# Four graph layers on one core: the second layer in a new order, with one group of lag between scores and value products

## The chip, the cores and the metric

The kernel runs on one core of a Trainium2 chip. The metric is device time in microseconds (us). Five engines work side by side, each through its own list of instructions, and meet only at semaphores: TensorE (PE in the profile), VectorE (DVE), ScalarE (ACT), GpSimd (POOL) and SyncE (SP), which issues the DMAs. A wait in front of an instruction holds everything behind it on the same engine.

## What is computed

`x` holds 64 graphs of 128 nodes with 256 features, `adj` one 128x128 adjacency for all. Four layers follow one another, each with a layer norm and a ReLU in front and a residual behind. The change touches the second:

```
h = relu(layernorm(x))
q = h @ Wq + bq;  k = h @ Wk + bk;  v = h @ Wv + bv          # 8 heads of 32
scores = q @ k.T / sqrt(32) + (1 - adj) * -1e9               # per graph and head
attn = softmax(scores)                                       # over the 128 keys
x = x + (attn @ v) @ Wo + bo
```

The first layer (`l0`) is a normalised bilinear product, the third (`l2`) a graph attention over the same adjacency, the fourth (`l3`) a product with the normalised adjacency and one weight.

## The kernel before

`x` stays in on-chip memory (`xs`) for the whole run. Each layer goes through G = 16 groups of 4 graphs; a group has two halves, called pairs, of PB = 2 graphs, numbered p = 2g + half, so the second layer has NP = 32 pairs. Each engine's program is written out by hand with its own `l1(g, ...)` and its own semaphore waits, so the order of the code is the order of the work.

For a group in the second layer TensorE does: `project_qk` (line 334, 24 matmuls of 512 columns, for q into banks 0 and 1 of the accumulation memory `ps`, for k into 2 and 3), `scores` of a pair (line 350, 16 matmuls of 32 rows by 128 columns, each two records in the trace), `turn_p` (line 363, four transposes of 128x128 that turn the probabilities of one graph and half of the heads), `apply_p` (line 374, probabilities times values), `project_o` (the output projection, line 241 with `o_hi`, `o_lo`), `v1` (the values, line 241 with `v_hi`, `v_lo`, 24 matmuls of 256 columns) and `turn` (line 256, eight transposes of the next group's normalised `xn`). Matrices are split into a high and a low part, so each projection is three products.

VectorE adds the mask (`wstage<-ps,maskb`, line 665) and takes the row maximum (line 670) of each graph of a pair, 1024 elements per partition each. GpSimd subtracts the maximum (`shift_scores`, line 1099). ScalarE takes the exponential (line 889), VectorE sums (line 675) and inverts (line 680), and GpSimd multiplies (`scale_probs`, line 1106). Then TensorE turns the probabilities, ScalarE copies them to `pr_t` (line 884) and TensorE multiplies them with `vals`. ScalarE copies the result's high part `o_hi` (line 895), VectorE makes its low part `o_lo` (line 684), TensorE projects it, and VectorE adds the projection to `xs` (`add1`, line 690).

Beside that every group prepares the next one: VectorE makes layer norm statistics (`stats`, lines 554 to 561), GpSimd the reciprocal deviation (`rstd_part`, lines 1046 to 1054), ScalarE `xn` (line 836), `h_t` (line 842) out of banks 0 and 1, and `h_hi` (line 846); GpSimd makes `h_lo = h_t - h_hi` (line 1058) and adds the output bias to `xs` (`add_row`, line 1062).

TensorE goes through a group so: project q and k, scores of the first pair, `attend(1, 2g-1)`, which turns and applies the probabilities of the pair before, the transposes of `xn`, v1, scores of the second pair, `attend(0, 2g)`. A pair's probabilities are thus used behind the scores of the next pair. `attend` weaves its parts together, since `pr_t` has two homes: turn 0, turn 1, half of `project_o`, apply 0, turn 2, apply 1, turn 3, the other half, apply 2, apply 3. Behind the last group the third layer starts with `project2(0)` (line 241 with `w_hi`, `w_lo`), and then come `attend` of the last pair, `spread_s2`, the last `project_o`, `turn` and `project2(1)`.

Of the kernel before, what the change touches and what calls it, by code (L numbers as in the profile page):

```python
# [12 lines left out]
def four_layer_graph_kernel(nc, x, adj, L0_gnn_Wq, L0_gnn_Wk, L0_gnn_Wv,  # L13
# [19 lines left out]
    PB = 2  # L33
# [8 lines left out]
    with ctx:  # L42
# [182 lines left out]
        def _(pe):  # L225
# [128 lines left out]
            def attend(half, p, project):  # L354


                def turn_p(j):
                    b2, f = divmod(j, C)
                    pe.wait_ge(S("prob_ready"), 2 * p + b2 + 1)
                    if j >= 2:  # L360
                        pe.wait_ge(S("pt_ready"), 4 * p + j - 1)
# [4 lines left out]
                def apply_p(j):
                    b2, f = divmod(j, C)
                    pe.wait_ge(S("pt_ready"), 4 * p + j + 1)
                    if j == 0 and not (isinstance(p, int) and p == 0):
                        pe.wait_ge(S("o_lo_ready"), p)  # L370
                    o = f * PB * N + b2 * N
                    for r in range(R):
                        v_cols = slice(f * P + r * HD, f * P + (r + 1) * HD)
                        m = pe.matmul(ps[r * HD:(r + 1) * HD, 6, o:o + N], vals[:, 0, 2 * half + b2, v_cols],
                                      pr_t[:, j % 2, r, :], start=True, stop=True)
                    return m

                turn_p(0)
                turn_p(1)
                if project:  # L380
                    project_o(p - 1, 0)
                apply_p(0)
                turn_p(2)
                apply_p(1)
                turn_p(3)
                if project:
                    project_o(p - 1, 1)
                apply_p(2)
                apply_p(3).then_inc(S("pv_done"), 1)

            def project_o(p, b2):

                if b2 == 0:
                    pe.wait_ge(S("o_lo_ready"), p + 1)
                    if not (isinstance(p, int) and p == 0):
                        pe.wait_ge(S("fin1"), p)
                m = proj_n(half_bank(7, b2), (o_hi, o_lo), nodes(b2), o1_hi, o1_lo)
# [8 lines left out]
            def l1(g, first):  # L406
# [11 lines left out]
                if first:  # L418
                    v1()
# [768 lines left out]
```

## Time and profile before

| | us |
|---|---|
| time of three runs, median (lowest to highest) | 828.34 (828.24 to 829.95) |
| the profiled execution, its own time | 829.58 |
| its span in the profile | 827.8 |
| TensorE (matmul) busy | 739.7 |
| VectorE busy | 654.3 |
| GpSimd busy | 542.6 |
| ScalarE busy | 530.8 |

The second layer takes 208.6 to 579.5 us of the span. In it GpSimd is busy nine tenths or more of each slice, and TensorE too; before and behind it GpSimd is far from busy. Busy times of TensorE include the depth of its pipeline: a matmul's record reaches over the start of the next, so what a block costs is read from start to start.

### The profile page before, as it was taken

The page shows a single profiled execution, that of the slowest core. Times are in us where ns is not written, and L with a number is a line of the kernel's source. Part 1 is how long each engine was busy: PE and PEld are TensorE (multiplying, and loading weights), DVE is VectorE, ACT ScalarE, POOL GpSimd, SP SyncE. Part 2 cuts the span into 40 slices and gives each one's busy share as a digit, 9 for nine tenths or more (in the row PEclk, how much of TensorE's full clock was granted, in tenths as well). Part 3 has the DMA queues.
Part 4 walks back from the last instruction along what each step waited for, and adds up shares of the span by engine and source line. Part 5 has one row for each costly group of instructions (what it writes and reads, how often), then busy time and mean ns, then how long its engine had stood idle before and what let it go on. Part 6 is the DMA issues. An engine that isn't in the chain of part 4 may idle for free.

```text
span 827.8 us, 18850 instructions
## 1 busy us (share of the span) xinstructions
PE 739.7 (89%) x6545; PEld 637.1 (77%) x6545; DVE 654.3 (79%) x1293; ACT 530.8 (64%) x870; POOL 542.6 (66%) x496
## 2 busy tenths in 40 slices
PE   5999999999699999999999999999687778877997
PEld 4888888888577777778777777877576667666997
DVE  4666667767878889888888888888589999977884
ACT  2655544555476776767767776777577777755662
POOL 1632323232499999999999999999545555546983
PEclk9999999999999999999999999999999999999999
DMA  6441000000000000000000000000000000001333
GB/s 221 150 132 45 0 0 0 0 0 0 1 2 0 0 0 1 0 0 0 0 0 0 0 0 0 0 0 0 0 1 0 0 0 0 0 1 51 116 113 127
DMA packets 20913, 19.94 MB, mean 24 GB/s; under 512 B 1696, under 2 KB 20768, under 8 KB 20896
## 3 DMA queue, kind: packets, MB, share of 16 engines
q1 hardware_dynamic: 20896, 19.73, 7.3%
q8 instruction: 8, 0.13, 0.1%
q14 instruction: 9, 0.07, 0.0%
HBM read 11.34 MB, written 8.39 MB: 24 GB/s over the span
## 4 chain that ended last, share of the span: by engine, by line
POOL 34%; issue 28%; PE 15%; DVE 15%; ACT 5%; POOLq 1%; DMA 1%; DVEq 0%; SPq 0%; ACTq 0%
POOL pr L1106 11%; PE ps L241 7%; POOL pr L1099 7%; POOL rstd L1051 4%; POOL h_lo L1058 4%; POOL xs L1062 4%; DVE sums L675 2%; PE ps L510 2%; ACT pr L889 2%; DVE st L554 2%; DVE xs L753 2%; DVE h_lo L732 2%; PE ps L334 1%; PE ps L459 1%; DVE xs L759 1%
## 5 line engine op out<-in xcount | busy, mean ns | idle before, releaser
L1099 POOL TENSOR_TENSOR pr<-wstage,mx 128x1024 f32<-128x1024 f32 x64 | 121.5, 1898 | 22.8 <-DVE mx L670 20.3
L1106 POOL TENSOR_TENSOR pr<-pr,rinv 128x1024 f32<-128x1024 f32 x64 | 120.7, 1897 | 15.5 <-DVE rinv L680 15.5
L665 DVE TENSOR_TENSOR wstage<-ps,maskb 128x1024 f32<-128x1024 f32 x64 | 77.5, 1211 | 36.2 <-PE ps L350 36.2
L836 ACT ACTIVATE xn<-xs,nmr,rstd 128x256 f32 (+1 forms) x192 | 99.4, 592 | 7.5 <-POOL nmr L1054 7.5
L884 ACT ACTIVATE pr_t<-ps 128x512 f32<-128x512 f32 x128 | 72.7, 593 | 46.1 <-PE ps L363 46.1
L675 DVE TENSOR_REDUCE sums<-pr 128x8 f32<-128x1024 f32 x64 | 78.0, 1219 | 20.8 <-ACT pr L889 20.8
L554 DVE BATCH_NORM_STATS2 st<-xs 128x6 f32 (+1 forms) x256 | 89.4, 411 | 5.1 <-DMA xs<-in_x_dram 4.2
L889 ACT ACTIVATE pr<-pr 128x1024 f32<-128x1024 f32 x64 | 67.9, 1062 | 39.1 <-POOL pr L1099 39.0
L1046 POOL TENSOR_TENSOR veps<-mv,eps_c 128x4 f32<-128x4 f32 x64 | 25.5, 399 | 97.1 <-DVE mv L561 97.1
L363 PE MATMUL ps<-ident,pr 128*128 128x128 f32 x512 | 79.3, 289 | 8.3 <-POOL pr L1106 6.9
L670 DVE TENSOR_REDUCE mx<-wstage 128x8 f32<-128x1024 f32 x64 | 78.1, 1220 | 2.2
L363 PEld LDWEIGHTS ps<-ident,pr 128*128 128x128 f32 x512 | 56.1, 144 | 26.3 <-issue 20.7
L1083 POOL TENSOR_TENSOR rnrm<-nrm,expo 128x4 f32<-128x4 f32 x16 | 31.6, 1977 | 66.5 <-DVE nrm L633 66.5
L1051 POOL TENSOR_TENSOR rstd<-veps,expo 128x4 f32<-128x4 f32 x64 | 66.0, 1031 | 0.0
L241 PE MATMUL ps<-v_hi,h_hi 128*128 128x256 f32 x256 | 55.2, 297 | 8.7 <-DVE xs L640 8.7
L241 PE MATMUL ps<-w_hi,h_hi 128*128 128x258 f32 (+1 forms) x192 | 41.2, 297 | 21.1 <-DVE h_lo L732 20.9
L256 PE MATMUL ps<-ident,xn 128*128 128x128 f32 x384 | 51.0, 276 | 0.7 <-DVE wstage L665 0.7
L241 PEld LDWEIGHTS ps<-w_hi,h_hi 128*128 128x128 f32 x192 | 30.8, 197 | 26.7 <-issue 26.3
L350 PE MATMUL ps<-buf_b,buf_a 32*128 32x128 f32 x1024 | 45.2, 288 | 6.7 <-ACT buf_b L906 5.6
L241 PE MATMUL ps<-v_lo,h_hi 128*128 128x256 f32 x256 | 51.1, 281 | 0.0
L241 PE MATMUL ps<-v_hi,h_lo 128*128 128x256 f32 x256 | 51.0, 280 | 0.0
L241 PEld LDWEIGHTS ps<-v_hi,h_hi 128*128 128x128 f32 x256 | 39.1, 189 | 15.2 <-DVE xs L640 14.8
(154 smaller groups left out, 2071.1 us busy)
## 6 DMA issues: line engine op xcount, KB each, us to landing
xs<-in_x_dram SPq DMA_DIRECT2D x16, 512.0 KB, 3.6
out_dram<-xs SPq DMA_DIRECT2D x15, 512.0 KB, 3.0
out_dram<-xs SPq DMA_DIRECT2D x2, 256.0 KB, 2.2
wq<-in_L_gnn_Wq_dram SPq DMA_DIRECT2D x1, 256.0 KB, 3.6
wk<-in_L_gnn_Wk_dram SPq DMA_DIRECT2D x1, 256.0 KB, 4.3
wv<-in_L_gnn_Wv_dram SPq DMA_DIRECT2D x1, 256.0 KB, 4.0
w_o<-in_L_gnn_Wo_dram SPq DMA_DIRECT2D x1, 256.0 KB, 5.5
wstage<-in_L_gnn_Wq_dram SPq DMA_DIRECT2D x1, 256.0 KB, 5.7
```

Source lines behind the costliest of these rows:

```text
L241: m = pe.matmul(o, h[:, c, cols], w[:, c, :], start=(i == 0 and c == 0), stop=(i == 2 and c == C - 1), skip_group_check=True)
L363: m = pe.transpose(ps[:, 4 + f, nodes(r)], pr[:, half, b2, r, f, :], ident[:])
L554: i = dve.bn_stats(st[:, b, :], xg(g, b, 1))
L665: dve.tensor_tensor(sc[:, b2], ps[:, 0:R, b2 * C * N:(b2 + 1) * C * N].rearrange("p r (f n) -> p r f n", f=C), maskb[:].unsqueeze(1).unsqu ...
L670: dve.tensor_reduce(mx[:, b2, :], sc[:, b2].rearrange("p r f n -> p (r f) n"), AX_X, ALU.max).then_inc(S("max_ready"), 1)
L675: dve.tensor_reduce(sums[:, b2], pr[:, half, b2].rearrange("p r f n -> p (r f) n"), AX_X, ALU.add)\
L836: i = act.activation(xn[:, b, :], xg(g, b, 1), ACT.Identity, bias=nmr[:, 0, b:b + 1], scale=rstd[:, 0, b:b + 1])
L884: act.activation(flat(pr_t[:, j % 2]), ps[:, 4 + j % C, :], ACT.Copy).then_inc(S("pt_ready"), 1)
L889: act.activation(t, t, ACT.Exp).then_inc(S("exp_ready"), 1)
L1051: pool.tensor_tensor(rstd[:, slot], veps[:], expo[:], ALU.pow).then_inc(rstd_done, 1)
L1099: pool.tensor_tensor(pr[:, half, b2].rearrange("p r f n -> p (r f) n"), sc[:, b2].rearrange("p r f n -> p (r f) n"), bcol(mx[:, b2, :], N) ...
L1106: pool.tensor_tensor(t, t, bcol(rinv[:, b2, :], N), ALU.mult).then_inc(S("prob_ready"), 1)
```

## The change

**TensorE.** In group g the scores of both pairs of g are taken, and the probabilities of both pairs of group g-1 are turned and applied: pair 2g-2 around the first scores, pair 2g-1 around the transposes of `xn`. `turn_p` now turns one graph (eight transposes), `apply_p` does a whole pair, and `project_o` a whole pair in one piece, one pair later than before. `v1` stands behind the second scores. The projections go k, q, k, q, and the wait for the first layer's end (`fin0`) stands ahead of all four, where in group 0 it stood between q and k. Behind the last group both of its pairs are left to do, where one was.

**Buffers.** `pr_t` has four homes of 128x512, one for each quarter of a pair, and `sums` and `rinv` have a set for each pair of a group.

**VectorE.** `stats` moves to the head of the group, both masks of the first pair come ahead of its maxima, the sums of both pairs come at the end, and `lo_1` (the same subtraction as `lo_part`) makes `h_lo`, behind the last mask and ahead of the last maximum.

**ScalarE.** The group begins with k, q, k, q; the exponentials of the second pair end it, behind `xn` of the group after next and the copy of the values (`take_v`), which now waits for the last `apply_p` of the same turn of the loop.

**GpSimd.** `lo_part` is gone. The order is `rstd_part`, two shifts, `add_row`, two shifts, four scalings; before it was shifts, scalings, `h_lo`, shifts, `rstd_part`, scalings, `add_row`.

```diff
-        pr_t = sb("pr_t", [P, 2, R, N])
+        pr_t = sb("pr_t", [P, PB * C, R, N])
...
+            def project_qk(g):
+                if not (isinstance(g, int) and g == 0):
+                    pe.wait_ge(S("masked"), 4 * g)
+                pe.wait_ge(hi_ready, g + G + 1)
+                pe.wait_ge(lo_ready, g + G + 1)
+                if isinstance(g, int) and g == 0:
+                    pe.wait_ge(S("fin0"), G)
                 for f in range(C):
+                    project_f(2, f, k1_hi, k1_lo, "k_done")
+                    project_f(0, f, q1_hi, q1_lo, "q_done")
...
+            def l1(g, first_o):
+                project_qk(g)
+                pe.wait_ge(S("v1_ready"), g)
+                turn_p(0, 2 * g - 2, 0)
+                scores(g, 0)
+                turn_p(0, 2 * g - 2, 1)
+                if first_o:
+                    project_o(2 * g - 3)
+                apply_p(0, 2 * g - 2)
+                pe.wait_ge(S("pt_ready"), 8 * g - 4)
+                turn_p(1, 2 * g - 1, 0)
+                turn_next(g)
+                turn_p(1, 2 * g - 1, 1)
                 scores(g, 1)
+                v1(g)
+                project_o(2 * g - 2)
+                apply_p(1, 2 * g - 1)
...
-            attend(1, NP - 1, True)
+            pe.wait_ge(S("v1_ready"), G)
+            turn_p(0, NP - 2, 0)
+            turn_p(0, NP - 2, 1)
+            project_o(NP - 3)
+            apply_p(0, NP - 2)
+            turn_p(1, NP - 1, 0)
+            turn_p(1, NP - 1, 1)
+            project_o(NP - 2)
+            apply_p(1, NP - 1)
             spread_s2(0)
-            for b2 in range(PB):
-                project_o(NP - 1, b2)
+            project_o(NP - 1)
...
+            def l1(g, stats_args, has_o, has_y):
+                stats(g + G + 2, *stats_args)
+                mask_scores(g, 0, 0)
+                mask_scores(g, 0, 1)
+                max_scores(g, 0, 0)
+                max_scores(g, 0, 1)
+                if has_o:
+                    o_lo_part(2 * g - 2)
+                if has_y:
+                    add1(g - 2, 1, 2 * g - 3)
+                mask_scores(g, 1, 0)
+                max_scores(g, 1, 0)
+                mask_scores(g, 1, 1)
+                lo_1(g + G + 1)
+                max_scores(g, 1, 1)
+                sum_probs(2 * g, 0, 0)
...
+            def l1(g, nxt, first=False):
+                take_k(g, 0)
+                take_q(g, 0)
+                take_k(g, 1)
                 take_q(g, 1)
...
+                    for j in range(PB * C):
+                        take_turned(2 * g - 2, j)
+                    o_hi_part(2 * g - 2)
+                    for j in range(C):
+                        take_turned(2 * g - 1, j)
+                h_part(g + G + 1, 0)
...
+                exponent(2 * g, 0, 1)
+                act.wait_ge(S("v1_done"), g + 1)
+                hi_part(g + G + 1)
+                normalise(g + G + 2, nxt)
+                take_v(g)
+                exponent(2 * g + 1, 1, 0)
...
-                    pool.wait_ge(S("pt_done"), 4 * p - 4)
+                    pool.wait_ge(S("pt_done"), 4 * p - 8 + C * (b2 + 1))
...
             def l1(g):
+                rstd_part(g + G + 2, xn_ready, g + G + 2)
+                for b2 in range(PB):
+                    shift_scores(g, 0, b2)
+                pool.wait_ge(S("fin0"), g + 1)
+                add_row(g, bo_row, "bias1")
+                for b2 in range(PB):
+                    shift_scores(g, 1, b2)
                 for half in range(2):
                     for b2 in range(PB):
-                        shift_scores(g, half, b2)
-                    if half:
-                        rstd_part(g + G + 2, xn_ready, g + G + 2)
-                    for b2 in range(PB):
                         scale_probs(2 * g + half, half, b2)
-                    if not half:
-                        lo_part(g + G + 1)
```

TensorE in the loop of the second layer, before, from the first scores on (L350 scores, L363 turns, L374 value products, L241 output projection; an ISA or REGISTER_ALU row computes a semaphore's number to wait for):

```order
L350 MATMUL ps<-buf_b,buf_a 128x128 x16
L359 ISA
L363 MATMUL ps<-ident,pr 128x128 x8
L396 REGISTER_ALU
L241 MATMUL ps<-o_hi 128x256 x2
L241 MATMUL ps<-o_lo,o_hi 128x256 x2
L241 MATMUL ps<-o_hi,o_lo 128x256 x2
L368 ISA
L374 MATMUL ps<-pr_t,vals 32x128 x4
L359 REGISTER_ALU
L363 MATMUL ps<-ident,pr 128x128 x4
```

The same place of the changed kernel, from the last projection matmul on (L333 projection, L362 scores, L373 turns):

```order
L333 MATMUL ps<-h_lo,q_hi 128x512 x2
L368 ISA
L373 MATMUL ps<-ident,pr 128x128 x8
L355 REGISTER_ALU
L362 MATMUL ps<-buf_b,buf_a 128x128 x16
L368 REGISTER_ALU
L370 ISA
L373 MATMUL ps<-ident,pr 128x128 x8
L394 REGISTER_ALU
L241 MATMUL ps<-o_hi 128x256 x2
L241 MATMUL ps<-o_lo,o_hi 128x256 x2
L241 MATMUL ps<-o_hi,o_lo 128x256 x2
```

The turns of one graph now stand between the projections and the scores that wait for them, and no value product stands between two turns of the same pair.

VectorE in the loop, before, from the second pair's last mask on (L665 mask, L670 maximum, L690 `add1`, L675 sum, L680 inverse, L684 `o_lo`):

```order
L665 TENSOR_TENSOR wstage<-ps,maskb 128x1024
L669 REGISTER_ALU
L670 TENSOR_REDUCE mx<-wstage 128x8
L690 ISA
L690 TENSOR_TENSOR xs<-ps,xs 128x512
L675 TENSOR_REDUCE sums<-pr 128x8
L680 RECIPROCAL rinv<-sums 128x8
L684 TENSOR_TENSOR o_lo<-ps,o_hi 128x512
```

The same place now (L678 mask, L691 `h_lo`, L686 maximum, L695 sum, L702 inverse):

```order
L678 TENSOR_TENSOR wstage<-ps,maskb 128x1024
L691 TENSOR_TENSOR h_lo<-h_t,h_hi 128x1024
L685 REGISTER_ALU
L686 TENSOR_REDUCE mx<-wstage 128x8
L694 REGISTER_ALU
L695 TENSOR_REDUCE sums<-pr 128x8
L701 REGISTER_ALU
L702 RECIPROCAL rinv<-sums 128x8
```

The subtraction for `h_lo` has come between the last mask and the last maximum, and the sum behind them is that of the group's first pair.

## Rows read from the trace of the kernel before

**Rows 1.** Windows: length, busy us (instructions) of PE, PEld, DVE, ACT, POOL, granted clock

```profile
302.13:556.64 254.51, 244.79 (x2641) 199.56 (x2641) 212.44 (x320) 183.64 (x275) 233.91 (x155) 1.00 0.00 0
```

**Rows 2.** Who waited for whom, 302 to 556 us: total, times, longest

```profile
DVE wstage L665 <- PE ps L350: 25.7, 11, 2.4
POOL pr L1106 <- DVE rinv L680: 10.3, 22, 0.6
```

**Rows 3.** TensorE in one group, timeline: start, duration, engine, line, what, idle before

```profile
302.13 0.70 PE L334 MATMUL ps<-h_hi,q_hi 128*128 128x512 f32 x2 [0.43 <-DVE wstage L665]
...
307.90 0.50 PE L350 MATMUL ps<-buf_b,buf_a 32*128 32x128 f32 x6
308.75 1.15 PE L350 MATMUL ps<-buf_b,buf_a 32*128 32x128 f32 x26 [0.35 <-ACT buf_b L906]
...
314.16 0.64 PE L374 MATMUL ps<-pr_t,vals 128*32 128x128 f32 x16
314.73 1.09 PE L256 MATMUL ps<-ident,xn 128*128 128x128 f32 x8
315.58 0.49 PE L241 MATMUL ps<-v_hi,h_hi 128*128 128x256 f32 x2
...
318.61 1.17 PE L350 MATMUL ps<-buf_b,buf_a 32*128 32x128 f32 x32
319.87 1.09 PE L363 MATMUL ps<-ident,pr 128*128 128x128 f32 x8
320.71 0.48 PE L241 MATMUL ps<-o_hi 128*128 128x256 f32 x2
```

**Rows 4.** Groups of instructions by line: busy us, mean ns, idle before and releaser

```profile
L1099 POOL TENSOR_TENSOR pr<-wstage,mx 128x1024 f32<-128x1024 f32 x64 | 121.5, 1898 | 22.8 <-DVE mx L670 20.3 <-PE ps L363 0.8
...
L1058 POOL TENSOR_TENSOR h_lo<-h_t,h_hi 128x1024 fp32r<-128x1024 f32 x16 | 38.0, 2374 | 0.0
...
L665 DVE TENSOR_TENSOR wstage<-ps,maskb 128x1024 f32<-128x1024 f32 x64 | 77.5, 1211 | 36.2 <-PE ps L350 36.2
L570 DVE TENSOR_TENSOR h_lo<-h_t,h_hi 128x1024 fp32r<-128x1024 f32 x17 | 20.8, 1226 | 0.0
...
L889 ACT ACTIVATE pr<-pr 128x1024 f32<-128x1024 f32 x64 | 67.9, 1062 | 39.1 <-POOL pr L1099 39.0
L842 ACT ACTIVATE h_t<-ps 128x1024 f32<-128x1024 f32 x33 | 33.6, 1017 | 7.6 <-PE ps L256 7.6
```

**Rows 5.** GpSimd, then VectorE, at the start of the fourth layer (timeline)

```profile
752.19 2.38 POOL L1062 TENSOR_TENSOR xs<-xs,b_row 128x1024 f32<-128x1024 f32 x1
...
753.68 1.96 DVE L759 SCALAR_TENSOR_TENSOR xs<-buf_b,xs 128x1024 f32<-128x1024 f32 x1
```

**Rows 6.** VectorE in the third layer, the same line (timeline)

```profile
613.46 1.19 DVE L759 SCALAR_TENSOR_TENSOR xs<-buf_b,xs 128x1024 f32 x1
```

**Rows 7.** TensorE at the borders of the second layer (timeline)

```profile
208.61 0.70 PE L334 MATMUL ps<-h_hi,q_hi 128*128 128x512 f32 x2 [0.79 <-DVE h_lo L570]
...
232.82 0.71 PE L334 MATMUL ps<-h_hi,q_hi 128*128 128x512 f32 x2
...
556.64 0.70 PE L334 MATMUL ps<-h_hi,q_hi 128*128 128x512 f32 x2 [0.36 <-DVE wstage L665]
...
579.51 0.51 PE L241 MATMUL ps<-w_hi,h_hi 128*128 128x258 f32 x2 [0.17 <-DVE wstage L665]
...
586.28 1.97 PE L363 MATMUL ps<-ident,pr 128*128 128x128 f32 x8 [3.61 <-POOL pr L1106]
...
599.27 0.48 PE L241 MATMUL ps<-w_hi,h_hi 128*128 128x258 f32 x2 [2.46 <-DVE h_lo L732]
```

**Rows 8.** VectorE ending the first layer (timeline)

```profile
209.44 1.66 DVE L640 SCALAR_TENSOR_TENSOR xs<-ps,rnrm,xs 128x256 f32<-128x256 f32 x4 [0.97 <-POOL rnrm L1083]
```

**Rows 9.** Two stretches behind idle times of TensorE (windows, as Rows 1)

```profile
226.80:231.00 4.20, 4.20 (x29) 2.77 (x30) 4.06 (x10) 1.79 (x3) 4.20 (x3) 0.50 0.00 0
...
600.10:603.20 3.10, 3.10 (x17) 3.10 (x16) 1.25 (x3) 1.37 (x3) 1.04 (x1) 0.50 0.03 5
```

More of the change, by code:

```diff
@@ L352, in scores, with turn_p @@
                 m.then_inc(S("s_done"), 1)
[L354 to L361, printed above, removed]
+            def turn_p(half, p, b2):
+                pe.wait_ge(S("prob_ready"), 2 * p + b2 + 1)
+                if b2:
+                    pe.wait_ge(S("pt_ready"), 4 * p + C)
+                for f in range(C):
                     for r in range(R):
@@ L364, in turn_p @@
                     m.then_inc(S("pt_done"), 1)
[L366 to L397, printed above, removed]
-                if b2 == PB - 1:
-                    m.then_inc(S("y_done"), 1)
@@ L401, in v1, with apply_p @@
-            def v1():
+            def apply_p(half, p):
+                pe.wait_ge(S("pt_ready"), 4 * p + PB * C)
+                if not (isinstance(p, int) and p == 0):
+                    pe.wait_ge(S("o_lo_ready"), p)
+                for b2 in range(PB):
+                    for f in range(C):
+                        o = f * PB * N + b2 * N
+                        for r in range(R):
+                            v_cols = slice(f * P + r * HD, f * P + (r + 1) * HD)
+                            m = pe.matmul(ps[r * HD:(r + 1) * HD, 6, o:o + N], vals[:, 0, 2 * half + b2, v_cols],
+                                          pr_t[:, C * b2 + f, r, :], start=True, stop=True)
+                m.then_inc(S("pv_done"), 1)
@@ L402, in v1, with project_o @@
+            def project_o(p):
+                pe.wait_ge(S("o_lo_ready"), p + 1)
+                if not (isinstance(p, int) and p == 0):
+                    pe.wait_ge(S("fin1"), p)
+                for b2 in range(PB):
+                    m = proj_n(half_bank(7, b2), (o_hi, o_lo), nodes(b2), o1_hi, o1_lo)
+                m.then_inc(S("y_done"), 1)
+            def v1(g):
+                if not (isinstance(g, int) and g == 0):
+                    pe.wait_ge(S("pt_ready"), 8 * g)
                 for b in range(GB):
@@ L673, in sum_probs, with max_scores, lo_1 @@
+            def max_scores(g, half, b2):
+                dve.wait_ge(S("masked"), 4 * g + 2 * half + b2 + 1)
+                dve.tensor_reduce(mx[:, b2, :], sc[:, b2].rearrange("p r f n -> p (r f) n"), AX_X,
+                                  ALU.max).then_inc(S("max_ready"), 1)
+            def lo_1(n):
+                dve.wait_ge(hi_ready, n + 1)
+                dve.tensor_tensor(h_lo[:], h_t[:], f32(h_hi[:]), ALU.subtract).then_inc(lo_ready, 1)
             def sum_probs(p, half, b2):
                 dve.wait_ge(S("exp_ready"), 2 * p + b2 + 1)
-                dve.tensor_reduce(sums[:, b2], pr[:, half, b2].rearrange("p r f n -> p (r f) n"), AX_X, ALU.add)\
+                dve.tensor_reduce(sums[:, 2 * half + b2], pr[:, half, b2].rearrange("p r f n -> p (r f) n"), AX_X, ALU.add)\
@@ L676, in sum_probs, with invert_sums @@
                    .then_inc(S("sums_own"), 1)
+            def invert_sums(p, half, b2):
                 dve.wait_ge(S("sums_own"), 2 * p + b2 + 1)
-                if not (isinstance(p, int) and p == 0):
-                    dve.wait_ge(S("prob_ready"), 2 * p + b2 - 1)
-                dve.reciprocal(rinv[:, b2], sums[:, b2]).then_inc(S("rinv_ready"), 1)
+                if not (isinstance(p, int) and p < 2):
+                    dve.wait_ge(S("prob_ready"), 2 * p + b2 - 3)
+                dve.reciprocal(rinv[:, 2 * half + b2], sums[:, 2 * half + b2]).then_inc(S("rinv_ready"), 1)
```

171 lines of the change are left out of this document (74 added, 97 removed).

## The prediction

> **What bounds the kernel now.** The page's busy times and its slices come first. From 208 to 580 us, the second layer, GpSimd and TensorE are both at nine tenths; elsewhere nothing changes, so I price this stage and its two borders. The windows over eleven groups [rows 1] give the period: 254.51 / 11 = 23.14 us per group, with 233.91 / 11 = 21.26 of GpSimd, 212.44 / 11 = 19.31 of VectorE, 183.64 / 11 = 16.69 of ScalarE, at the full clock. TensorE's 244.79 / 11 = 22.25 is no content, since records overlap. Neither engine is full: GpSimd idles 1.9 us per group. The waits say why [rows 2]: VectorE waits 2.4 us per group for scores, GpSimd twice 0.5 us for an inverse. Each pair goes down scores, mask, maximum, shift, exponential, sum, inverse, scaling, turn, and in the old order two of these nine steps always lie next to each other on engines that have nothing else to do. It is a chain through GpSimd, with hand-overs of 0.4 us in between.
>
> **What TensorE really needs.** From start to start [rows 3]: the 24 projection matmuls 5.77 (302.13 to 307.90); scores of a pair 1.26 (318.61 to 319.87), twice; eight turns 0.85 (319.87 to 320.71), four times, and 0.85 for `xn` (314.73 to 315.58); v1 3.03 (315.58 to 318.61); half of the value products of a pair 0.57 (314.16 to 314.73), so about 1.05 for a pair in one piece, twice; `project_o` is half of v1, with its ends 1.6, twice. Sum 5.8 + 2.5 + 3.4 + 0.85 + 3.0 + 2.1 + 3.2 = 20.9. The change moves these and takes none away: 20.9 is a floor for the period. The other floors: GpSimd 21.26 - 2.37 (`h_lo`, [rows 4]) = 18.9, VectorE 19.31 + 1.23 (the same subtraction there, [rows 4]) = 20.5, ScalarE 16.7 unchanged. The four homes of `pr_t` cost no instruction.
>
> **The new group, walked through.** TensorE begins group g at 0 (estimates, from the durations above). Projections to 5.8, first turns to 6.6. The last q is converted meanwhile (about 0.6, half of the 1.02 for twice the elements, [rows 4]), so the scores start at 6.6 without the 0.35 that they waited before [rows 3], and end at 7.9. Turns to 8.7, `project_o` to 10.3, value products to 11.4, turns to 12.2, `xn` to 13.1, turns to 13.9. The second scores want banks 0 and 1 back: `xn` is complete at 13.3 and `h_t` takes 1.02 [rows 4], so they start at 14.4 (**a wait of 0.5**) and end at 15.7. v1 to 18.7, `project_o` to 20.3, value products to 21.4. Everything that these need from the group before is ready by then, which the lag is for. So 20.9 + 0.5 = 21.4 if nothing else closes later.
>
> Three loops lie close behind.
> - *`h_lo`.* v1 is complete at 18.8, `h_hi` (about 1.06, as long as the exponential of the same size, [rows 4]) at 19.9, `h_lo` (1.23) at 21.1. But it is a subtraction of two operands in on-chip memory, and such a one waited for GpSimd in this trace: line 759 took 1.96 us when GpSimd had begun 1.5 us earlier and held on to 754.57 [rows 5], and 1.19 undisturbed [rows 6]. Here the shift of the second pair starts at 18.4, when its maximum is ready, and ends at 20.3, so `h_lo` ends at about 21.5. The next projections wait for it: **a period of 21.6** with the hand-over.
> - *Exponential ahead of k.* The last maximum ends at 22.6, its shift (1.90) at 24.6, its exponential (1.06) at 25.6, then k, q, k at 0.6 each: 27.4. The last q matmuls end at 21.6 + 5.8 = 27.4. No wait, but no slack either.
> - *VectorE and GpSimd.* Behind the last maximum stand four sums, four inverses, `add1` and `o_lo` (6.6 us), then `stats` (1.8) and two masks of 1.21 [rows 4], done at 33.4, or 11.8 in the next group; `xn`'s turns need the banks at 12.2. Slack 0.4. GpSimd has 2.7 us to spare per group.
>
> The Trainium skill, in "SBUF — State Buffer", section "Who interferes with whom", has the rule for the first loop: a VectorE instruction with two inputs in on-chip memory and a GpSimd instruction that reads it exclude each other, and the one that started first keeps the port to its end. By that rule the trace agrees: 754.57 to the end at 755.64 is 1.07, nearly a whole undisturbed instruction. Without the exclusion `h_lo` would end at 21.1 and the period would be 21.4, and the sum 2.8 us less.
>
> **Borders.** Fill: the projections of group 0 now wait for the first layer's last sum, 209.44 + 1.66 = 211.1 [rows 8], and start at 211.2 instead of 208.61 [rows 7], behind 3.3 us of idle TensorE. Behind an idle time of 3.3 us and one of 2.5 us the granted clock in this trace is 0.50, its lower level of 1.2 GHz, for 3 to 4 us [rows 9, 7]; that doubles some 2 us of work. So projections to 219.1, scores to 221.1, both masks to 223.6, `xn` 224.8, `h_t` 225.8, scores 227.2, v1 230.3, `h_hi` 231.4, `h_lo` 232.6: group 1 starts at about 233, as before (232.82, [rows 7]). It has no probabilities to turn in group 0, which pays for the late start. Group 1 lacks one `project_o` and may run its first 2 us of work at the lower clock: about a normal period, 21.4.
> Drain: behind `project2(0)` (3.0 us) there are now two pairs. The first turns wait for scaling 1 of 4: the last shift ends at 24.6, the scalings at 26.5, 28.3 and, behind the sums, 30.8 and 32.6, or 4.9, 6.7, 9.2 and 11.0 from the start of `project2(0)`. Turns to 5.7 and 7.6, `project_o` 9.2, products 10.3, turns to 11.1 and, once the copies have freed the banks, 13.0, `project_o` 14.6, products 15.6, `o_hi` and `o_lo` to 17.0, `project_o` 18.7, `xn` 19.7, `h_hi` and `h_lo` of the third layer 22.2. Before it was 599.27 - 579.51 = 19.8, with a wait of 3.61 and the lower clock behind it [rows 7]. So the drain costs 2.4 more.
>
> **The sum**, from 208.61 to `project2(1)`: before 599.27 - 208.61 = 390.7. Now 24.4 (to 233.0) + 21.4 + 14 x 21.6 + 22.2 = 370.4. The difference is 20.3 us; whatever follows starts from the same state. 829.58 - 20.3 = 809.3 for the profiled execution, whose time is 1.24 over the median; on the median 828.34 it is **808**.
>
> **Rivals**, on the median (a period 0.1 longer is 1.4 us).
> - *A. As walked*: 21.2 to 22.0, so 802 to 814. 0.50.
> - *B. TensorE alone bounds.* If the wait for `h_t` and the lock hide, and the clock does not fall at the fill, the period is 20.9 to 21.2: 14 x 0.5 = 7 less and 2 at the fill, 797 to 802. For it: GpSimd and VectorE have room. Against it: the wait for `h_t` is in the code's order. 0.13.
> - *C. Hand-overs.* The loop over maximum, shift, exponential, k and scores has some nine hand-overs with no slack. Before, GpSimd lost 0.4 to 0.5 at each of two inverses per group [rows 2]. At 0.1 more for each of nine, 0.9 us x 14 = 13: 814 to 824. 0.20.
> - *D. The lock in the other order: slower.* If GpSimd reaches the second pair's shift only when `h_hi` is nearly done, `h_lo` waits a whole shift (1.90) instead of 0.4, and the last maximum, shift, exponential, k and the projections all stand behind it: 21.6 + 1.5 = 23.1. `add_row` (2.38, like [rows 5]) right ahead of that shift is what could delay it; it decides from 1.3 us later than I have it. 14 x 1.5 = 21, and with the borders up to 6 more: 829 to 835. For it: GpSimd's order lets nothing pass. Against it: in my walk GpSimd is free at 18.3. That rule of the page gives this time too, if the shift comes first in every group. 0.12.
> - *E. The gain is given back just so*, a period of 23.05 (21.6 + 20.3 / 14). 0.03. That the change does not do what it says is excluded by the order of the rows: the turns stand ahead of the scores in every group.
> The rest, 0.02, lies between C and E, and counts as faster.
>
> **Numbers.** Faster than 0.2% (about what a measurement of this kernel can tell from no change): A, B, C and the rest, 0.85. Same 0.03. Slower 0.12. For the range: A and C hold 0.70, and half of B and the rest carry it to 0.8: 799 to 824.
>
> **What the changed profile would show.** A distance of 21.6 between the first projections of two groups, full clock; GpSimd at 18.9 busy per group, without `h_lo`, and scalings that wait for little; VectorE at 20.5 or a little more. The wait of the second scores for `h_t` 0.5. `h_lo` on VectorE longer than 1.23, up to 1.7, with a shift in flight. Group 1 at 233, and 22 us from `project2(0)` to `project2(1)`. Wrong if the projections wait over 1 us for `h_lo` (D), if the first scores wait for k or q (C), or if the first masks start so late that `xn`'s turns wait.

## The result, and the profile after

| | before | after |
|---|---|---|
| time, median of 4 runs each (lowest to highest) | 828.92 (828.24 to 829.95) | 818.78 (818.20 to 819.30) |
| the profiled execution, its own time | 829.58 | 818.70 |
| its span | 827.8 | 816.9 |
| granted TensorE clock, mean over the span | 0.984 | 0.977 |

The ratio is 0.9882, with a 95% interval of 0.9868 to 0.9896: the kernel is 10.1 us faster. The forecast was 808, a gain of 20.3. The direction is right and the time lies in the range; the gain is half of the forecast, and the rest of this document is about the other half.

First the page of after, the first lines of its slices (one slice is 20.4 us; the second layer reaches from slice 11 into slice 28, its last pairs into slice 29):

```profile
PE   5999999999689999999999999998788788767997
...
DVE  4667667666768999999999999999399999968884
...
POOL 1632323232278888889988888888255555546983
PEclk9999999999779999999999999999899999999999
```

In most slices of the second layer GpSimd has gone from nine tenths to eight; VectorE and TensorE are at nine. The clock row has two dents, one at each border of the layer. Before, no slice was below 9.

The windows over thirteen groups in the middle (columns as [rows 1]), then the start and the end of the layer: group 0, the stretch from `project2(0)` to `project2(1)`, and group 1:

```profile
256.91:541.57 284.66, 269.62 (x3120) 236.18 (x3121) 264.55 (x391) 215.89 (x327) 245.59 (x169) 1.00 0.00 0
...
209.44:234.58 25.14, 18.18 (x120) 15.22 (x121) 15.75 (x29) 10.31 (x16) 9.61 (x8) 0.70 0.00 1
563.36:588.27 24.91, 18.08 (x168) 16.09 (x169) 13.63 (x27) 12.24 (x23) 10.90 (x9) 0.86 0.00 1
234.58:256.91 22.33, 21.00 (x229) 17.86 (x229) 18.31 (x28) 16.51 (x26) 18.87 (x13) 0.92 0.01 2
```

A group takes 284.66 / 13 = 21.90 us, where it took 23.14 [rows 1]. GpSimd is busy 245.59 / 13 = 18.9 of it, VectorE 264.55 / 13 = 20.35. The clock is full inside the layer, 0.70 over group 0, 0.92 over group 1 and 0.86 over the drain.

The waits from 256 to 541 us (columns as [rows 2]):

```profile
POOL pr L1149 <- DVE mx L686: 30.8, 13, 2.4
...
DVE wstage L678 <- PE ps L362: 12.4, 13, 1.1
...
PE ps L333 <- DVE h_lo L691: 11.4, 13, 0.9
...
PE ps L362 <- ACT h_t L880: 3.2, 13, 0.2
```

VectorE's wait for scores fell from 2.3 per group [rows 2] to 12.4 / 13 = 0.95. TensorE now has a wait of its own: its projections wait in every group for `h_lo`, 11.4 / 13 = 0.88 us. The timelines of the three engines around it show why (columns as [rows 3]). TensorE first:

```profile
388.22 0.70 PE L333 MATMUL ps<-h_hi,k_hi 128*128 128x512 f32 x2 [0.92 <-DVE h_lo L691]
...
402.59 1.17 PE L362 MATMUL ps<-buf_b,buf_a 32*128 32x128 f32 x32 [0.24 <-ACT h_t L880]
...
410.13 0.70 PE L333 MATMUL ps<-h_hi,k_hi 128*128 128x512 f32 x2 [0.93 <-DVE h_lo L691]
```

GpSimd:

```profile
404.62 2.42 POOL L1112 TENSOR_TENSOR xs<-xs,bo_row 128x1024 f32 x1
407.00 1.91 POOL L1149 TENSOR_TENSOR pr<-wstage,mx 128x1024 f32<-128x1024 f32 x1
411.27 1.90 POOL L1149 TENSOR_TENSOR pr<-wstage,mx 128x1024 f32<-128x1024 f32 x1 [2.37 <-DVE mx L686]
```

VectorE:

```profile
407.91 2.07 DVE L691 TENSOR_TENSOR h_lo<-h_t,h_hi 128x1024 fp32r<-128x1024 f32 x1 [0.38 <-ACT h_hi L884]
409.90 1.21 DVE L686 TENSOR_REDUCE mx<-wstage 128x8 f32<-128x1024 f32 x1
```

`h_lo` begins at 407.91, 0.9 us behind the start of GpSimd's shift. The shift ends at 407.00 + 1.91 = 408.91 and `h_lo` at 409.98: 1.07 later, almost a whole undisturbed subtraction of 1.23 [rows 4]. TensorE starts 0.15 behind that.

### Where the forecast's 20.3 us went

From the last sum of the first layer to `project2(1)`. The first layer itself ended at 211.10 before [rows 8] and at 209.30 after; the change touches nothing there, so these 1.8 us of the profiled executions are left out, and the columns start at 211.10 and at 209.30. The sum in the trace of after:

```profile
207.64 1.66 DVE L653 SCALAR_TENSOR_TENSOR xs<-ps,rnrm,xs 128x256 f32<-128x256 f32 x4 [0.97 <-POOL rnrm L1133]
```

| term | before | forecast | after | after less forecast |
|---|---|---|---|---|
| to the start of group 1 | 21.7 | 21.9 | 25.3 | +3.4 |
| group 1 | 23.1 | 21.4 | 22.3 | +0.9 |
| groups 2 to 15 (14) | 323.6 | 302.4 | 306.45 | +4.0 |
| drain, to `project2(1)` | 19.8 | 22.2 | 24.9 | +2.7 |
| sum | 388.2 | 367.9 | 379.0 | +11.1 |

The gain in this stage is 9.2 us, where the sum had 20.3. Behind `project2(1)` nothing moved: 228.5 us before (827.8 - 599.27), 228.6 after (816.9 - 588.27). The loss has two sources: a period that was forecast 0.3 too short, and 7 us at borders whose chains were walked nearly right, but, save for some 2 us of group 0, at the full clock. The borders in the trace of after, TensorE:

```profile
209.44 1.19 PE L333 MATMUL ps<-h_hi,k_hi 128*128 128x512 f32 x2 [3.42 <-DVE xs L653]
...
221.90 1.97 PE L256 MATMUL ps<-ident,xn 128*128 128x128 f32 x8 [2.48 <-DVE wstage L678]
225.08 2.09 PE L362 MATMUL ps<-buf_b,buf_a 32*128 32x128 f32 x32 [1.21 <-ACT h_t L880]
...
234.58 1.05 PE L333 MATMUL ps<-h_hi,k_hi 128*128 128x512 f32 x2 [2.50 <-DVE h_lo L691]
```

The windows of these stretches, and of the drain's slow one:

```profile
209.40:212.50 3.10, 3.06 (x7) 2.48 (x8) 2.86 (x8) 0.06 (x1) 0.00 (x0) 0.50 0.00 0
...
225.00:229.00 4.00, 3.92 (x41) 3.73 (x42) 1.74 (x2) 2.10 (x2) 4.00 (x2) 0.50 0.00 0
234.60:236.50 1.90, 1.90 (x5) 1.51 (x6) 1.90 (x2) 1.90 (x4) 0.86 (x1) 0.54 0.00 0
570.30:576.40 6.10, 6.08 (x53) 5.58 (x53) 2.59 (x13) 1.99 (x3) 5.29 (x6) 0.53 0.01 3
```

Three idle times of 3.42, 2.48 and 2.50 us are each followed by work at a granted clock of 0.50 to 0.54, so all or nearly all of it at the lower level of 1.2 GHz. The eight turns of `xn` took 1.97 us instead of 1.09, the scores 2.09 instead of 1.17 [rows 3].

### The profile page after: what moved, and what is told of

It reads as the page before. It is cut to its first block, busy times and chain, and to the rows that moved or that the text cites. A ratio compares the mean times of both kernels' runs of the same rounds, so it can differ in the third digit from the quotient of the medians.

```text
span 816.9 us, 18855 instructions
## 1 busy us (share of the span) xinstructions
PE 719.8 (88%) x6545; PEld 641.3 (79%) x6545; DVE 671.3 (82%) x1309; ACT 529.0 (65%) x870; POOL 505.1 (62%) x480
## 4 chain that ended last, share of the span: by engine, by line
PE 47%; issue 22%; DVE 16%; ACT 6%; POOL 6%; DMA 2%; SPq 1%; DVEq 0%; POOLq 0%; ACTq 0%
PE ps L241 14%; PE ps L333 12%; PE ps L373 6%; PE ps L362 5%; DVE h_lo L691 4%; PE ps L465 3%; PE ps L523 3%; POOL rstd L1105 2%; DVE xs L791 2%; PE ps L386 2%; DVE st L567 2%; ACT h_t L880 2%; ACT h_hi L884 2%; PE ps L256 2%; DMA xs<-in_x_dram 2%
## 5 line engine op out<-in xcount | busy, mean ns | idle before, releaser
L678 DVE TENSOR_TENSOR wstage<-ps,maskb 128x1024 f32<-128x1024 f32 x64 | 76.2, 1212 | 23.2 <-PE ps L362 23.2
L1100 POOL TENSOR_TENSOR veps<-mv,eps_c 128x4 f32<-128x4 f32 x64 | 25.6, 400 | 105.8 <-DVE mv L574 105.8
L927 ACT ACTIVATE pr<-pr 128x1024 f32<-128x1024 f32 x64 | 67.7, 1060 | 20.6 <-POOL pr L1149 20.5
L922 ACT ACTIVATE pr_t<-ps 128x512 f32<-128x512 f32 x128 | 69.5, 597 | 16.4 <-PE ps L373 16.4
L686 DVE TENSOR_REDUCE mx<-wstage 128x8 f32<-128x1024 f32 x64 | 76.2, 1211 | 0.6
L695 DVE TENSOR_REDUCE sums<-pr 128x8 f32<-128x1024 f32 x64 | 75.1, 1194 | 0.0
L373 PE MATMUL ps<-ident,pr 128*128 128x128 f32 x512 | 69.9, 280 | 3.5 <-POOL pr L1156 1.9
L373 PEld LDWEIGHTS ps<-ident,pr 128*128 128x128 f32 x512 | 56.7, 142 | 12.9 <-issue 4.1
L241 PE MATMUL ps<-v_hi,h_hi 128*128 128x256 f32 x256 | 56.6, 303 | 8.6 <-DVE xs L653 8.6
L241 PE MATMUL ps<-w_hi,h_hi 128*128 128x258 f32 (+1 forms) x192 | 40.8, 295 | 21.3 <-DVE h_lo L770 20.5
L241 PEld LDWEIGHTS ps<-v_hi,h_hi 128*128 128x128 f32 x256 | 40.3, 194 | 17.0 <-DVE xs L653 14.7
L241 PE MATMUL ps<-v_lo,h_hi 128*128 128x256 f32 x256 | 51.9, 285 | 0.0
L241 PE MATMUL ps<-v_hi,h_lo 128*128 128x256 f32 x256 | 51.8, 284 | 0.0
L241 PEld LDWEIGHTS ps<-w_hi,h_hi 128*128 128x128 f32 x192 | 30.6, 196 | 27.0 <-issue 27.0
L256 PEld LDWEIGHTS ps<-ident,xn 128*128 128x128 f32 x384 | 44.9, 145 | 2.7 <-DVE wstage L678 2.7
```

The costliest lines, as they stand in the source:

```text
L241: m = pe.matmul(o, h[:, c, cols], w[:, c, :], start=(i == 0 and c == 0), stop=(i == 2 and c == C - 1), skip_group_check=True)
L256: m = pe.transpose(ps[:, bank + c, nodes(b)], xn[:, b, c * P:(c + 1) * P], ident[:])
L678: dve.tensor_tensor(sc[:, b2], ps[:, 0:R, b2 * C * N:(b2 + 1) * C * N].rearrange("p r (f n) -> p r f n", f=C), maskb[:].unsqueeze(1).unsqu ...
L686: dve.tensor_reduce(mx[:, b2, :], sc[:, b2].rearrange("p r f n -> p (r f) n"), AX_X, ALU.max).then_inc(S("max_ready"), 1)
L695: dve.tensor_reduce(sums[:, 2 * half + b2], pr[:, half, b2].rearrange("p r f n -> p (r f) n"), AX_X, ALU.add)\
```

## The experiments

Two theories stood at first. *Lock*: the period of 21.9 is set by `h_lo` waiting for the shift. *Second ring*: it is set by the loop over the last maximum, shift, exponential, k, q and scores, and `h_lo` only happens to be last. For the borders: *clock* against *chain* (the order alone). For what bounded the kernel before: *GpSimd's load* against a *ring* of dependences.

### e1: `h_lo` with one operand in on-chip memory

Both inputs of the kernel's subtraction are in on-chip memory (SBUF); here the first is read from the accumulation memory (PSUM) instead. The product with zero makes `h_lo` zero, so this kernel leaves the low part of `h` out of q, k and v.

```
-  dve.tensor_tensor(h_lo[:], h_t[:], f32(h_hi[:]), ALU.subtract).then_inc(lo_ready, 1)
+  dve.scalar_tensor_tensor(flat(h_lo[:]), flat(ps[:, 0:2, :]), 0.0, f32(flat(h_hi[:])),
+                           ALU.mult, ALU.mult).then_inc(lo_ready, 1)
```

> The changed kernel, but VectorE's h_lo takes its first operand from the accumulation memory (banks 0 and 1, which it may read there) instead of h_t and multiplies by zero: same size, same place, same waits, one operand in on-chip memory instead of two; so h_lo is zero and the low product is left out of the values of the second layer. Theory (the lock sets the period): h_lo falls from 2.07 to about 1.2 us, the projections of the next group stop waiting 0.9 us for it, and the period falls from 21.91 to 20.9 to 21.1, all that TensorE needs: 14 x 0.9 = 12 us, 806 to 808. Rival (hand-overs along maximum, shift, exponential, k and scores set the period): h_lo gets shorter but the wait moves to the first scores, the period stays at 21.7 to 21.9 and the time above 815.

Measured: 803.62 us (802.08 to 805.43), ratio to before 0.968 (0.966 to 0.971), 15.2 less than after. The period is 21.05, and nothing of the projections' wait is left. VectorE:

```profile
401.02 1.22 DVE L691 SCALAR_TENSOR_TENSOR h_lo<-ps,h_hi 128x1024 fp32r<-128x1024 f32 x1 [0.38 <-ACT h_hi L884]
```

It starts as far behind `h_hi` as in after and takes 1.22 instead of 2.07. That is the lock, 0.85 us in every group, 14 x 0.85 = 12 of the 15 us. The time lies 2 us under the range expected, because the clock fell less here. The windows over group 1 and over the drain, both in the order of after:

```profile
234.59:255.07 20.48, 19.48 (x228) 16.74 (x229) 17.86 (x28) 16.07 (x26) 18.84 (x13) 1.00 0.01 2
549.80:572.01 22.21, 15.33 (x169) 13.62 (x169) 13.62 (x27) 12.76 (x25) 10.90 (x9) 1.00 0.00 1
```

In after the clock over them was 0.92 and 0.86. The drain is 2.7 shorter than there, and group 1 is 1.85 shorter, of which 0.85 is the lock.

### e2: the new order, with `h_lo` left on GpSimd

```
   shift_scores(g, 1, 0)
+  pool.wait_ge(hi_ready, g + G + 2)
+  pool.tensor_tensor(h_lo[:], h_t[:], f32(h_hi[:]), ALU.subtract).then_inc(lo_ready, 1)
   shift_scores(g, 1, 1)
```

and `lo_1` is taken out of VectorE's group.

> The changed kernel with one part undone: GpSimd makes h_lo again, between the two shifts of the second pair, and VectorE does not. Theory: h_hi is ready 1 us before that shift ends, so h_lo ends 2.4 us behind the shift, 1.3 us later than on VectorE; the projections wait for it: period 23.1 to 23.3, 836 to 838, slower than before the change. Rival (GpSimd's time never mattered in the new order, since it idles 2.4 us just there, and the wait moves elsewhere): within 1 us of the changed kernel.

Measured: 830.67 us (827.75 to 833.96, 10 runs), ratio 1.002 (1.000 to 1.004). TensorE:

```profile
419.02 0.71 PE L333 MATMUL ps<-h_hi,k_hi 128*128 128x512 f32 x2 [1.75 <-POOL h_lo L1165]
```

Most groups take 22.7 and the projections wait 1.75 for GpSimd's `h_lo`. The period was expected 0.4 to 0.6 longer and the time 5 to 7 us longer, so the size missed. What stands is that the new order, with `h_lo` on GpSimd at this place, gains nothing: the groups in the middle are 0.4 shorter than the 23.14 of before, and group 0 (25.6), group 1 (23.6) and the drain (20.9) take that back.

### e3: the second pair's shifts behind `h_lo`

GpSimd waits for `h_lo`, so no shift is in flight beside it. The price is a later first shift.

```
   add_row(g, bo_row, "bias1")
+  pool.wait_ge(lo_ready, g + G + 2)
   for b2 in range(PB):
       shift_scores(g, 1, b2)
```

> The changed kernel with one wait more: GpSimd waits for h_lo before the first shift of the second pair, so the two cannot meet. Nothing is left out. Theory of the lock: h_lo takes 1.23, the maximum behind it ends 0.8 us earlier, but both shifts now stand behind h_lo in a row, so that the last one ends only 0.3 us earlier; exponential, q and k then bound at a period of 21.5 to 21.6: 812 to 814. Rival (no lock, h_lo is slow for another reason): h_lo stays near 2 us, the added wait delays the shift and the time is 2 to 10 us over the changed kernel.

Measured: 815.61 us (814.35 to 816.54), ratio 0.983 (0.980 to 0.985), period 21.76. Two lines of its trace, GpSimd and then VectorE, and one of TensorE:

```profile
409.87 3.76 POOL L1149 TENSOR_TENSOR pr<-wstage,mx 128x1024 f32<-128x1024 f32 x2 [2.74 <-DVE h_lo L691]
...
408.38 1.22 DVE L691 TENSOR_TENSOR h_lo<-h_t,h_hi 128x1024 fp32r<-128x1024 f32 x1 [0.38 <-ACT h_hi L884]
...
417.08 1.17 PE L362 MATMUL ps<-buf_b,buf_a 32*128 32x128 f32 x32 [0.45 <-ACT buf_a L948]
```

`h_lo` is down to 1.22 with the very instruction of after, which settles the lock by a second way. But the period falls by 0.15 only, and the time lies 2 us over the range expected: the first scores now wait 0.45 for q. The edit itself has lengthened this second ring. Both shifts now follow `h_lo` in a row, and the last ends 413.63 - 409.60 = 4.03 behind it, where in after it was 413.17 - 409.98 = 3.19; the 0.85 that the lock gave back is spent there. How close the second ring is in after itself stands in that trace, ScalarE (k, then the last q) and TensorE (the end of the last q's product):

```profile
415.31 0.69 ACT L937 ACTIVATE buf_b<-ps,bk_c 128x512 f32<-128x512 f32 x1
416.00 0.69 ACT L948 ACTIVATE buf_a<-ps,bqs_c 128x512 f32<-128x512 f32 x1
...
415.35 0.62 PE L333 MATMUL ps<-h_lo,q_hi 128*128 128x512 f32 x2
```

The steps from k to q and q to k ahead of these are 0.57 apart and this one is 0.69, as the last product is complete only at 415.97. So the second ring has 0.1 us of slack in after. Here the forecast had it right ("no wait, but no slack either").

### e4: e3, and the first k and q ahead of the last exponential

```
+  if not (isinstance(g, int) and g == G - 1):
+      take_k(g + 1, 0)
+      take_q(g + 1, 0)
   exponent(2 * g + 1, 1, 1)
```

with the same two taken away from the head of the next group.

> As the kernel with the shift behind h_lo, and ScalarE converts the first k and q of the next group ahead of the last exponential. Nothing is left out. Theory: this takes the last exponential off the way to the scores, TensorE alone bounds, period 20.9 to 21.1, time 805 to 808. If the sums of the second pair (behind that exponential) are what counts, no better than the kernel without it, 812 to 815.

Measured: 808.09 us (806.61 to 811.05), ratio 0.975 (0.972 to 0.978), period 21.31, where 20.9 to 21.1 was expected. With both loops loosened the kernel is 10.7 us faster than after, but TensorE alone does not bound it yet: the last k and q still stand behind the last exponential. ScalarE, then TensorE:

```profile
410.49 0.70 ACT L948 ACTIVATE buf_a<-ps,bqs_c 128x512 f32<-128x512 f32 x1
...
409.56 0.63 PE L333 MATMUL ps<-h_lo,q_hi 128*128 128x512 f32 x2
411.25 1.17 PE L362 MATMUL ps<-buf_b,buf_a 32*128 32x128 f32 x32
```

The last q is converted 0.3 us later than its product is complete, and the scores stand behind it. The drain took 24.4: the first turns wait 2.74 for a scaling, where they wait 1.89 in e1, since the shifts run later, and the clock is 0.63 to 0.80 from 560 to 566 us.

### e5: matmuls that keep TensorE busy at the borders

Matmuls whose results nobody reads, put where TensorE idles: 11 ahead of the wait for `fin0`, 10, 4 and 10 in group 0, 9 ahead of the first turns of the drain.

```
+  def warm(bank, n):
+      for _ in range(n):
+          pe.matmul(ps[:, bank, :], q1_hi[:, 0, 0:P], flat(q1_hi[:]), start=True, stop=True,
+                    skip_group_check=True)
```

> The changed kernel with 44 matmuls of 512 columns added whose result nobody reads: 11 ahead of the first projections of the second layer, 10 behind the first scores, 4 behind the turns of xn and 10 behind v1 of group 0, and 9 behind the third layer's first projections. They lie in the idle times of TensorE at the borders. Theory (the clock at the borders): TensorE stays at its upper level, group 0 takes 21 to 22 us instead of 25.1, group 1 about 20.6 instead of 22.3, the drain 22.2 instead of 24.9: 7 to 8 us less, 810.5 to 812. Rival (the borders are long because of the chain itself, an extra pair and the later start, not of the clock): no change or up to 3 us more, since the added work stands in the way; 818 to 822.

Measured: 809.75 us (808.88 to 810.39), ratio 0.977 (0.974 to 0.980), 9.0 less than after, with more work in it. Group 0 takes 20.6 instead of 25.1, group 1 21.3, the drain 22.2; the inner period is 21.90 as in after. Windows over group 0 and the drain:

```profile
209.00:231.00 22.00, 19.36 (x151) 15.36 (x150) 18.54 (x32) 12.16 (x18) 9.60 (x8) 1.00 0.01 1
556.00:581.00 25.00, 19.20 (x217) 16.83 (x215) 16.25 (x29) 14.81 (x29) 11.91 (x10) 0.99 0.01 2
```

And TensorE's rows that answer to those above, from its timeline:

```profile
220.18 1.09 PE L256 MATMUL ps<-ident,xn 128*128 128x128 f32 x8
222.48 1.17 PE L363 MATMUL ps<-buf_b,buf_a 32*128 32x128 f32 x32 [0.28 <-ACT h_t L890]
230.54 0.71 PE L333 MATMUL ps<-h_hi,k_hi 128*128 128x512 f32 x2 [1.58 <-DVE h_lo L701]
```

So the borders' chains at the full clock are 20.6, 21.3 and 22.2, and what after has beyond that, 4.5 + 1.0 + 2.7 = 8.2 us, is the clock. The new order's drain of two pairs is 22.2 long, as forecast.

### e6: q ahead of the wait for the first layer

In group 0 alone the order is q, q, then the wait for `fin0`, then k, k, nearly as it was before the change.

```
+  for f in range(C):
+      project_f(0, f, q1_hi, q1_lo, "q_done")
   pe.wait_ge(S("fin0"), G)
+  for f in range(C):
+      project_f(2, f, k1_hi, k1_lo, "k_done")
+  return
```

> The changed kernel with the order of group 0 undone: q, q, then the wait for the end of the first layer, then k, k, as before the change, on TensorE and on ScalarE. Theory: the projections start 2.6 us sooner, TensorE has no 3.4 us of idle time ahead of them and keeps its upper level, so the scores of group 0 come 4 to 5 us sooner: 813.5 to 815. Rival (group 0 is bound by what follows the scores): under 1.5 us.

Measured: 814.27 us (812.52 to 815.17), ratio 0.983 (0.980 to 0.986), 4.5 less than after. The first idle time of 3.42 is gone and the projections run at the full clock. The one behind them has grown, in the timeline of TensorE:

```profile
217.99 1.97 PE L256 MATMUL ps<-ident,xn 128*128 128x128 f32 x8 [3.69 <-DVE wstage L683]
```

So the moved wait makes the first idle time, and with the clock behind it it costs 4.5 us. This overlaps with the 8.2 us of e5 and is no further loss. The prediction had counted this wait and its idle time, and said that having nothing to turn in group 0 pays for it.

### e7: the kernel before, with `h_lo` on VectorE

```
   mask, second graph of the second pair
+  lo_part(g + G + 1)
   maximum of it
```

and `lo_part` is taken out of GpSimd's group.

> The kernel before with one part of the change alone: h_lo on VectorE, behind the last mask of a group, and not on GpSimd; old order, old lag. Theory (a ring of dependences, not GpSimd's load, set the old period: shift, exponential, sum, statistics, mask, maximum, mask, projections, scores, mask, maximum, mask, maximum, shift): GpSimd's relief gives nothing and h_lo lengthens the ring by 1.2 us: period 24.2 to 24.4, 845 to 848. Rival (GpSimd's 21.3 us per group set it): the period falls by 1 to 2 us, 800 to 815.

Measured: 869.67 us (868.52 to 873.16), ratio 1.049 (1.046 to 1.052). The move alone costs 41 us. The direction is that of the ring theory, the time is 22 to 25 us over it. VectorE, from its timeline:

```profile
412.23 2.10 DVE L570 TENSOR_TENSOR h_lo<-h_t,h_hi 128x1024 fp32r<-128x1024 f32 x1
```

TensorE:

```profile
414.48 0.70 PE L334 MATMUL ps<-h_hi,q_hi 128*128 128x512 f32 x2 [2.36 <-DVE h_lo L570]
```

Windows over two groups in a row, and over the first 3.5 us of the second:

```profile
389.44:414.48 25.04, 22.24 (x241) 18.12 (x241) 21.16 (x31) 16.81 (x26) 18.94 (x13) 1.00 0.00 0
414.48:440.98 26.50, 23.77 (x240) 19.29 (x241) 21.16 (x31) 17.04 (x26) 18.98 (x13) 0.94 0.00 0
414.48:418.00 3.52, 3.52 (x10) 2.82 (x11) 3.46 (x5) 1.57 (x3) 2.46 (x4) 0.62 0.00 0
```

`h_lo` meets a shift here too (2.10), TensorE idles 2.4 us ahead of the projections, and behind many of these idle times the clock falls. Of the fourteen groups from 233.10 to 595.50, six take 25.0 to 25.3 us with a mean clock of 1.00, and eight take 26.5 with 0.94. So the 1.45 between the two kinds goes with the clock, and 8 x 1.45 = 12 us of the 41 with it. The shorter ones are 1.9 over the 23.14 of before, 14 x 1.9 = 27 us: the 1.23 of an undisturbed `h_lo`, which the theory had, and most of the 0.87 that the lock adds. Together that is 39 of the 41 us.

### e8: everything together

e4, the order of e6 in group 0, and the added matmuls of e5 without the first 11.

> The shift behind h_lo, k and q ahead of the last exponential, q ahead of the wait in group 0 and the added matmuls of group 0 and of the drain; nothing is left out. If borders and period are separate causes their gains add up: 808.1 less 7 to 8, 799 to 801.5. If a shorter fill is given back in group 1, 803 to 806.

Measured: 800.71 us (799.59 to 801.24), ratio 0.966 (0.963 to 0.969): 28 us faster than before and 18 faster than the change as it came. Period 21.32; the mean clock is 0.989. That is what was expected if the borders and the period are separate causes.

### e9: the kernel before, without GpSimd's `h_lo`

```
-  pool.tensor_tensor(h_lo[:], h_t[:], f32(h_hi[:]), ALU.subtract).then_inc(lo_ready, 1)
+  pool.tensor_tensor(junk[:], eps_c[:], eps_c[:], ALU.add).then_inc(lo_ready, 1)
```

> The kernel before, in which GpSimd's h_lo of the second layer (2.37 us per group) is left out: an addition of 128x4 stands in its place and h_lo keeps what the first layer left in it. Everything else stays. Theory (the ring of dependences through shift, exponential, sum, statistics, mask, maximum, projections and scores set the old period, and GpSimd's h_lo lay in its idle time): period 23.0 to 23.2, 826 to 829. Rival (the chain through GpSimd, as the prediction had it): 2.2 us less per group, period 20.9 to 21.2, 794 to 800.

Measured: 829.46 us (828.03 to 830.44, 10 runs), ratio 0.9995 (0.998 to 1.001), period 23.15. GpSimd:

```profile
415.35 1.90 POOL L1100 TENSOR_TENSOR pr<-wstage,mx 128x1024 f32<-128x1024 f32 x1 [2.30 <-DVE mx L671]
```

`h_lo` is not computed in the second layer of this kernel. 2.37 us of work per group left GpSimd, and the time did not move: the engine idles 2.30 in the same place. GpSimd's load did not bound the kernel before, and `h_lo` on GpSimd was free; with e7, where the same subtraction on VectorE lengthens every group, that speaks for a ring of dependences.

### e10: two homes for the transposed probabilities

`pr_t` gets two homes instead of four, and the value products of a pair are taken graph by graph, so that a home is read before it is filled again.

```
-  pr_t = sb("pr_t", [P, PB * C, R, N])
+  pr_t = sb("pr_t", [P, C, R, N])
...
-  apply_p(0, 2 * g - 2)
+  apply_p(0, 2 * g - 2, 0)
+  ...
+  apply_p(0, 2 * g - 2, 1)
```

> The changed kernel with two homes for transposed probabilities instead of four: the value products of a pair's first graph have to stand ahead of the turns of its second. Nothing is left out. Theory: in the second pair they then wait for the low half of the first pair's result on VectorE, which comes 1 us later, and the second scores stand behind them; period 22.6 to 23.0, 829 to 833. Rival (the homes are worth nothing, since the products fill the wait for h_t): within 2 us of the changed kernel.

Measured: 832.51 us (831.32 to 834.92, 10 runs), ratio 1.004 (1.002 to 1.005), period 23.0. TensorE:

```profile
408.57 0.64 PE L384 MATMUL ps<-pr_t,vals 128*32 128x128 f32 x16 [1.00 <-DVE o_lo L709]
```

The first half of the products, taken earlier, waits 1.00 for VectorE to have read bank 6. So in this order of the products the homes carry 1.1 us per group, and with two of them the reordering is worth nothing.

## Why the prediction was half right

- **What bounded the kernel before: half right.** "Neither engine is full" holds, and e9 shows it. But the chain that was named runs on through GpSimd's scaling to the turns, and with GpSimd's work on the path e9 would have gained some 30 us. The rows of before give another ring; from GpSimd's shift on, each step with its own engine's timeline:

```profile
291.86 1.90 POOL L1099 TENSOR_TENSOR pr<-wstage,mx 128x1024 f32<-128x1024 f32 x1 [0.29 <-DVE mx L670]
293.96 1.05 ACT L889 ACTIVATE pr<-pr 128x1024 f32<-128x1024 f32 x1
295.04 1.22 DVE L675 TENSOR_REDUCE sums<-pr 128x8 f32<-128x1024 f32 x1 [0.32 <-ACT pr L889]
...
310.05 1.22 DVE L665 TENSOR_TENSOR wstage<-ps,maskb 128x1024 f32<-128x1024 f32 x1 [2.34 <-PE ps L350]
314.99 1.90 POOL L1099 TENSOR_TENSOR pr<-wstage,mx 128x1024 f32<-128x1024 f32 x1 [0.27 <-DVE mx L670]
```

  Behind the sum VectorE makes the inverse, `stats`, mask, maximum and mask without a pause, the projections follow at 302.13 and the scores at 308.75 [rows 3], then two masks and two maxima up to the next shift. Two such shifts are 314.99 - 291.86 = 23.13 apart, as every step of a loop is; what makes this the ring is that each step begins 0.3 us or less behind the end of the one before it. One shift of 1.90 is all that lies on it of GpSimd's 21.3. The forecast did not use this; it walked the new order.
- **Content of TensorE: right.** 20.9 forecast; e1, where nothing but the 0.25 for `h_t` is left, has 21.05 - 0.25 = 20.8.
- **Wait for `h_t`: 0.5 forecast, 0.24 measured.** The second scores start 402.59 - 388.22 = 14.37 into the group, as walked (14.4); what precedes them is 0.25 longer. With this the period without the lock is 21.05, not 21.4.
- **The lock: the failed step of the middle.** The mechanism was named, its size was missed. The walk has the shift at 18.4 to 20.3 and `h_lo` ready at 21.5. Measured: 407.00 - 388.22 = 18.8 (GpSimd comes straight from `add_row`), end 20.7, ready 21.8, projections 21.9. That is 0.3 x 14 = 4 us of the sum. And since the rest closes at 21.05, the lock's price is 0.85 per group, where the walk charged 0.2. This was taken as a detail of the sum, when it set the period of the new kernel and was worth 12 of the 15 us that e1 gains.
  The rule of the Trainium skill ("SBUF — State Buffer", section "Who interferes with whom") is borne out: two operands in on-chip memory and a reading GpSimd instruction exclude each other, and the later one waits to the end of the first (2.07, with 1.07 behind the shift's end). Its other half, that one such operand does not contend, is what e1 measures: 1.22.
- **Second ring: right.** No slack, as said: 0.1 us in after, and e3 and e4, where the lock is gone, are bound by it.
- **Borders: the failed step of the ends.** The sum has a clock that "doubles some 2 us of work" at the fill, and nothing at the drain. The clock fell behind each of three idle times of the fill, and in the drain for 6 us: 8.2 us by e5, of which the sum had counted about 2. The chains at the full clock were walked nearly right: the drain 22.2 against 22.2 in e5, group 1 21.4 against 21.3, group 0 some 19.8 (the 21.8 from 211.2 to 233.0, less the 2) against 20.6.
- **Rivals.** A's period (21.2 to 22.0) holds the 21.90, its time (802 to 814) does not, for the borders. B (797 to 802) needed both waits to hide; C's form, late k or q, appears only in e3. The time fell into C's interval (814 to 824) by another cause. D did not happen: `h_lo` meets a shift that is half done, never a whole one; its longest is 2.08.

It stays open when an idle time is followed by the lower clock. In e7 it was so behind eight of thirteen nearly equal ones (2.25 to 2.61 us). In e1, which has the order of after, the clock held in group 1 behind the same 2.50 us, and in the drain behind 1.89 where after had 1.90. There, after has a wait of 0.84 for `h_lo` ahead of `project2(0)` besides; but in e3 the clock fell in the drain without that wait, behind one of 2.73 ahead of the first turns. e1 also differs in that its `h_lo` is zero, and no run tells whether that matters.

## What to carry to other kernels

When one operation moves to another engine, look at what that engine shares with its neighbours at just that moment, and price the undisturbed loop beside it: the same subtraction was free on GpSimd in the old order, cost 41 us on VectorE there (12 of them with the clock), and in the new order was worth 12 us on VectorE (after against e2), where its pace depended on where its operand lay. Price the period by the ring with all its waits, since taking 2.4 of GpSimd's 21.3 us per group away changed nothing. At the borders of a stage, list the idle times of TensorE and price the work behind them at the lower clock as well; work that nobody reads can pay for itself there (9 us here).

## What had not been expected of the hardware

- Idle times of TensorE of 2.5 us were followed by stretches at a granted clock of 0.50 to 0.54 in after, and in e7 one of 2.36 by 0.62 over the next 3.5 us. Others of the same length were not: five groups of e7 behind 2.26 to 2.29 us, and group 1 of e1 behind 2.50, ran at 1.00.
- In the same order, with idle times that differ by 0.84 us in one place, the mean clock of the drain was 0.86 in after and 1.00 in e1. That is worth 2.7 us.
